# A graph layer with decaying neighbour weights: another order of the steps, and normalisation of two chunks during the loading

### What is the reference?

```python
support = input @ weight                       # 4096 x 64
mask = (adj != 0).astype(support.dtype)        # 4096 x 4096
rank = jnp.cumsum(mask, axis=1)
deg = rank[:, -1:]
k = jnp.minimum(deg, 100.0)
pos = rank - (deg - k)
w = mask * jnp.where(pos > 0, 0.5 ** (k - pos), 0.0)
h = x + w @ support + bias
m, v = mean(h, axis=-1), var(h, axis=-1)
out = (h - m) / sqrt(v + 1e-05)
```

### What was edited?

The steps follow a list in which chunks 0 and 1 come more often in the middle, so that their last steps are 115 and 125 of 0 to 131; chunks 2 and 3 end at 130 and 131. The loads are laid out in that order, in pieces of four steps (2 MB, 16 KB to a partition), with pieces of two at both ends and eight of one step at the last; the ring keeps 20 slots of one step. Chunk 0 is copied, turned, squared and scaled between later steps, chunk 1 partly so. Squares are taken by ACT from the turned sums in PSUM; their sums over 64 features are six halving adds on Pool for chunks 0 and 1 and a reduction on DVE for 2 and 3, in place of matmuls. The power -0.5 on Pool gives the scale of chunks 0 to 2; chunk 3 keeps root and reciprocal.

```diff
+def _schedule(blocks):
+    left = [blocks - 1] * 4
+    steps = []
+    def take(*chunks):
+        for c in chunks:
+            steps.append((left[c], c))
+            left[c] -= 1
+    for n in range(12):
+        take(0, 1, 2, 3)
+    for n in range(3):
+        take(0, 1, 0, 2, 3)
+    for n in range(2):
+        take(0, 1, 0, 2, 1, 3)
+    while left[0] >= 0:
+        take(0, 1, 2, 3)
+    while left[1] >= 0:
+        take(1, 2, 3)
+    while left[2] >= 0:
+        take(2, 3)
+    return steps
+
+def _pieces(steps):
+    sizes = [2, 2] + [4] * ((steps - 4 - 20) // 4) + [2] * 4 + [1] * 8
...
-    RING = 10
+    SLOTS = 20
-    WRING = 6
+    WRING = 8
+    SINGLES = STEPS - 8
+    COPY = 5
+    TURN = 7
+    SQUARE = 6
+    NORM = 12
+    final = [max(s for s in range(STEPS) if sched[s][1] == c) for c in range(CH)]
...
# sync
-            for m in range(PIECES):
-                if m >= RING:
-                    sp.wait_ge(marked, CH + m - RING + 1)
...
+            for n, (first, size) in enumerate(pieces):
+                if first + size - SLOTS > CH:
+                    sp.wait_ge(marked, first + size - SLOTS)
+                slot = (first - CH) % SLOTS
+                sp.dma_start(adj_sb[:, slot:slot + size].rearrange("p s e -> p (s e)"),
+                             adj[(first - CH) * P * C:(first - CH + size) * P * C].rearrange("(p e) -> p e", p=P)
+                             ).then_inc(adj_in[n % ARRIVALS], 16)
+            for n, c in enumerate((0, 1, 3, 2)):
+                sp.wait_ge(normed, n + 1)
                 sp.dma_start(out_rows[:, :, c * TC // 2:(c + 1) * TC // 2, :], y[:, c]).then_inc(out_done, 16)
...
# gpsimd
-            gp.tensor_tensor(sq[:, 0], hT[:, 0], hT[:, 0], ALU.mult).then_inc(squared_pool, 1)
+            for c in range(2):
+                tiles = slice(c * TC, (c + 1) * TC)
+                pool.wait_ge(squared, c + 1)
+                for n in range(6):
+                    w = D >> n + 1
+                    if n > 0:
+                        pool.wait_ge(summed_pool, 6 * c + n)
+                    gp.tensor_tensor(sq[:, tiles, 0:w], sq[:, tiles, 0:w], sq[:, tiles, w:2 * w],
+                                     ALU.add).then_inc(summed_pool, 1)
...
+                gp.tensor_scalar(var[:, tiles], sq[:, tiles, 0], 1.0 / D, EPS, ALU.mult,
+                                 ALU.add).then_inc(varied_pool, 1)
+                pool.wait_ge(varied_pool, c + 1)
+                gp.tensor_tensor(rstd[:, tiles], var[:, tiles], mhalf[:], ALU.pow).then_inc(powered, 1)
+            tiles = slice(2 * TC, 3 * TC)
+            pool.wait_ge(varied, 1)
+            gp.tensor_tensor(rstd[:, tiles], var[:, tiles], mhalf[:], ALU.pow).then_inc(powered, 1)
# tensor
+            for s in range(1, STEPS + LAG):
+                if s < STEPS:
+                    count(s)
                 if s >= LAG:
                     product(s - LAG)
                 if RES0 <= s < RES0 + 8 * CH and s % 8 == 0:
                     residual((s - RES0) // 8)
...
+                for c in range(2):
+                    if s == final[c] + TURN:
+                        turn(c)
             turn(2)
...
             turn(3)
# scalar
+            def square(c):
+                act.wait_ge(turned, c + 1)
+                nc.scalar.activation(sq[:, c * TC:(c + 1) * TC, :].rearrange("p (n h) d -> p n h d", h=2), h_ps[c],
+                                     ACT.Square).then_inc(squared, 1)
             for s in range(STEPS):
                 weigh(s)
+                for c in range(2):
+                    if s == final[c] + SQUARE:
+                        square(c)
+            act.wait_ge(multiplied, final[2] + 1)
+            nc.scalar.activation(hT[:, 2], sums[:, 2], ACT.Identity, bias=bias_c[:, 0:1]).then_inc(copied_act, 1)
+            square(2)
+            square(3)
+            act.wait_ge(varied, 2)
+            nc.scalar.activation(root[:], var[:, 3 * TC:], ACT.Sqrt, scale=0.25).then_inc(rooted, 1)
# vector
+            for s in range(CH, SINGLES, 2):
+                mark(s, 2)
+                carry(s)
+                carry(s + 1)
...
+                if s == (final[0] + COPY) // 2 * 2:
+                    copy(0)
+            for s in range(SINGLES, STEPS):
+                mark(s, 1)
+                carry(s)
+                if s == final[0] + NORM:
+                    norm(0)
+                if s == final[1] + COPY:
+                    copy(1)
...
             v.tensor_scalar(weights[(STEPS - 1) % WRING][:, H:], bits[:, (STEPS - 1) % 2, H:], start[:, 0:1], 0.0, ALU.add,
                             ALU.max).then_inc(weighed_dve, 1)
+            copy(3)
+            norm(1)
+            sum_squares(2)
+            sum_squares(3)
+            tiles = slice(3 * TC, 4 * TC)
             dve.wait_ge(rooted, 1)
...
+            norm(3)
+            norm(2)
```

More of the change, by code:

```diff
@@ L3 @@
 from contextlib import ExitStack
+def _schedule(blocks):
[17 more added lines that the diff above has]
+        take(2, 3)
+    assert left == [-1] * 4
+    return steps
+def _pieces(steps):
+    sizes = [2, 2] + [4] * ((steps - 4 - 20) // 4) + [2] * 4 + [1] * 8
+    firsts = [4 + sum(sizes[:n]) for n in range(len(sizes))]
+    assert firsts[-1] + 1 == steps
+    return list(zip(firsts, sizes))
 def gnn_decay_resnorm_kernel(nc: bass.Bass, xwb: bass.AP, adj: bass.AP, adj_last: bass.AP, out: bass.AP):
@@ L36, in gnn_decay_resnorm_kernel @@
     PIECE = 2 * C
-    PIECES = FULL * N // PIECE
-    RING = 10
+    SLOTS = 20
+    ARRIVALS = 16
     MRING = 4
-    WRING = 6
+    WRING = 8
     LAG = 2
@@ L43, in gnn_decay_resnorm_kernel @@
     WARM = 14
-    HALVED = PIECES - 2
+    SINGLES = STEPS - 8
[3 more added lines that the diff above has]
+    NORM = 12
+    sched = _schedule(NB)
+    pieces = _pieces(STEPS)
+    final = [max(s for s in range(STEPS) if sched[s][1] == c) for c in range(CH)]
+    before, after = {}, {}
+    for s, (b, c) in enumerate(sched):
+        if b < NB - 1:
+            before[s] = max(e for e in range(s) if sched[e][1] == c)
+            after[before[s]] = s
+    assert final == [115, 125, 130, 131]
     RES0 = 64
@@ L68, in sem @@
             return ctx.enter_context(nc.semaphore(name))
-        adj_sb = [sb(f"adj_sb{n}", [P, PIECE], fp32) for n in range(RING)]
+        adj_sb = sb("adj_sb", [P, SLOTS, C], fp32)
         last_sb = sb("last_sb", [P, C], fp32)
@@ L89, in gnn_decay_resnorm_kernel @@
         start = sb("start", [P, 1], fp32)
-        sq = sb("sq", [P, CH, H], fp32)
-        quarters = sb("quarters", [P, 2], fp32)
-        eps = sb("eps", [P, 1], fp32)
+        sq = sb("sq", [P, TILES, D], fp32)
+        ss = sb("ss", [P, TILES], fp32)
         var = sb("var", [P, TILES], fp32)
[L94 to L97, removed]
+        mhalf = sb("mhalf", [P, TC], fp32)
+        root = sb("root", [P, TC], fp32)
+        inverse = sb("inverse", [P, TC], fp32)
+        other = sb("other", [P, TC], fp32)
+        std = sb("std", [P, TC], fp32)
         rstd = sb("rstd", [P, TILES], fp32)
@@ L104, in gnn_decay_resnorm_kernel @@
         h_ps = [sums[:, c].rearrange("p (n h d) -> p n h d", h=2, d=D) for c in range(CH)]
-        ss_ps = bits[:, 0, 0:TILES]
         w_sb, bias_sb = xT_sb[:, WCOL:WCOL + D], xT_sb[:, WCOL + D:WCOL + D + 1]
@@ L110, in gnn_decay_resnorm_kernel @@
         x_in = [sem(f"x_in{n}") for n in range(2)]
-        half_in = [sem(f"half_in{n}") for n in range(4)]
         last_in = sem("last_in")
-        adj_in = [sem(f"adj_in{n}") for n in range(RING)]
+        adj_in = [sem(f"adj_in{n}") for n in range(ARRIVALS)]
         pool_step = sem("pool_step")
@@ L118, in gnn_decay_resnorm_kernel @@
         w_zero = sem("w_zero")
-        quarters_done = sem("quarters_done")
+        mhalf_done = sem("mhalf_done")
         warm_zero = sem("warm_zero")
@@ L131, in gnn_decay_resnorm_kernel @@
         copied = sem("copied")
-        squared_act, squared_pool = sem("squared_act"), sem("squared_pool")
+        copied_act = sem("copied_act")
+        squared = sem("squared")
         turned = sem("turned")
@@ L138, in gnn_decay_resnorm_kernel @@
         multiplied = sem("multiplied")
+        summed_pool, varied_pool = sem("summed_pool"), sem("varied_pool")
         summed = sem("summed")
+        varied = sem("varied")
+        powered = sem("powered")
         rooted = sem("rooted")
         stepped = sem("stepped")
-        normed, normed_act = sem("normed"), sem("normed_act")
+        normed = sem("normed")
         out_done = sem("out_done")
@@ L194, in _ @@
             gp.memset(ident[:], 0.0).then_inc(ident_done, 1)
-            gp.memset(quarters[:], 0.0).then_inc(quarters_done, 1)
-            gp.memset(eps[:], EPS / 4).then_inc(quarters_done, 1)
+            gp.memset(mhalf[:], -0.5).then_inc(mhalf_done, 1)
             pool.wait_ge(ident_done, 1)
@@ L199, in _ @@
                              pattern=[[-1, P]], channel_multiplier=1).then_inc(ident_done, 1)
[L200 to L205, removed]
```

(95 more changed lines are left out.)

### What does the profiler show before the change?

One profiled execution on the slowest core, in us unless ns is written; L12 is line 12 of the kernel. 1 busy time (PEld: TensorE's weight loads), 2 busy tenths in 40 slices (PEclk: granted clock), 3 DMA queues, 4 the chain that ended last, 5 costly groups with the idle time before them and its releaser, 6 DMA issues.

```text
span 187.1 us, 3858 instructions
## 1 busy us (share of the span) xinstructions
PE 173.1 (93%) x1434; PEld 85.4 (46%) x1434; DVE 148.4 (79%) x242; ACT 151.6 (81%) x152; POOL 4.1 (2%) x27
## 2 busy tenths in 40 slices
PE   7979999999999999999999999999999999999960
PEld 2756664444434444443353535445554444444750
DVE  4889999999989887877787876958877778886641
ACT  3389999888889888888595969969998889888521
POOL 6000000000000000000000000000000000001000
PEclk9999999999999999999999999999999999999965
DMA  5999999999999999999999999999999999960006
GB/s 185 432 426 424 419 422 420 419 420 420 412 420 427 415 426 422 417 419 422 417 424 424 420 415 422 422 419 424 415 419 420 420 422 415 414 266 3 0 0 224
DMA packets 11040, 70.03 MB, mean 374 GB/s; under 512 B 1168, under 2 KB 2192, under 8 KB 3088
## 3 DMA queue, kind: packets, MB, share of 16 engines
q1 hardware_dynamic: 10752, 69.55, 90.1%
q10 hardware_dynamic: 272, 0.26, 0.4%
HBM read 68.76 MB, written 1.05 MB: 373 GB/s over the span
## 4 chain that ended last, share of the span: by engine, by line
DMA 64%; PE 20%; DVE 8%; SPq 3%; ACT 1%; issue 1%; DVEq 0%
DMA adj_sb<-in_adj_dram 64%; PE sums L255 8%; PE bits L239 6%; DVE marks L387 5%; PE sums L222 3%; SPq L156 2%; PE bits L269 2%; ACT weights L331 1%; DVE marks L393 1%; PE sums L262 1%; DVE y L471 1%; DVE rest L406 0%; DVEq L60 0%; SPq L151 0%; SPq L150 0%
## 5 line engine op out<-in xcount | busy, mean ns | idle before, releaser
L331 ACT ACTIVATE weights<-bits,start 128x1024 int16<-128x1024 f32 x128 | 139.2, 1111 | 19.0 <-PE bits L239 18.9
L255 PE MATMUL sums<-weights,parts 128*64 128x512 bf16 x792 | 107.7, 379 | 0.1
L387 DVE TENSOR_SCALAR marks<-adj_sb 128x2048 bf16<-128x2048 f32 x62 | 75.8, 1222 | 13.6 <-DMA adj_sb<-in_adj_dram 13.2
L239 PE MATMUL bits<-marks,rule 128*64 128x512 bf16 x528 | 80.3, 383 | 6.3 <-DVE marks L393 1.8
L255 PEld LDWEIGHTS sums<-weights,parts 128*64 128x64 bf16 x792 | 45.8, 110 | 39.9 <-ACT weights L331 0.9
L393 DVE TENSOR_SCALAR marks<-weights 1x1024 int16<-1x1024 int16 x128 | 49.4, 412 | 12.1 <-ACT weights L331 4.2
L239 PEld LDWEIGHTS bits<-marks,rule 128*64 128x64 bf16 x528 | 27.0, 109 | 48.0 <-DVE marks L393 26.9
L321 ACT ACTIVATE support<-sums,scale 128x512 f32<-128x512 f32 x4 | 2.8, 688 | 6.1 <-PE sums L216 6.1
L222 PE MATMUL sums<-xT_sb,centre 64*64 64x512 f32 x16 | 7.6, 1039 | 0.0
L274 PE MATMUL bits<-warm 128*128 128x512 bf16 x14 | 5.0, 533 | 1.3 <-DVE warm L409 1.3
L206 POOL TENSOR_TENSOR sq<-hT 128x512 f32<-128x512 f32 x1 | 1.0, 1039 | 167.8 <-DVE hT L444 167.8
(11 more groups left out here) (52 smaller groups left out, 34.1 us busy)
## 6 DMA issues: line engine op xcount, KB each, us to landing
adj_sb<-in_adj_dram SPq DMA_DIRECT2D x62, 1024.0 KB, 23.6
adj_sb<-in_adj_dram SPq DMA_DIRECT2D x4, 512.0 KB, 22.4
out_dram<-y SPq DMA_DIRECT2D x3, 256.0 KB, 2.4
xT_sb<-in_xwb_dram SPq DMA_DIRECT2D x1, 571.5 KB, 5.6
xT_sb<-in_xwb_dram SPq DMA_DIRECT2D x1, 526.0 KB, 3.8
last_sb<-in_adj_last_dram SPq DMA_DIRECT2D x1, 512.0 KB, 4.6
out_dram<-y ACTq DMA_DIRECT2D x1, 256.0 KB, 3.0
```

Of the source, the lines that this page charges most:

```text
L239: last = mm(bits[rows, s % 2, lo:lo + H], rule[:, rows], marks[s // 2 % MRING][:, m:m + H], start=True, stop=True)
L255: last = mm(sums[h * D:(h + 1) * D, c], parts[:, k, u, a], w[:, h * H:(h + 1) * H], start=(b == NB - 1 and a == 0), stop=(b == 0 and a == ...
L331: nc.scalar.activation(weights[s % WRING][:, 0:width], bits[:, s % 2, 0:width], ACT.Relu, bias=b0[:, 0:1]).then_inc(weighed, 1)
L387: v.tensor_scalar(marks[n % MRING][:], adj_sb[m % RING][:], 0.0, None, ALU.not_equal).then_inc(marked, 1)
```

### How fast was the old version?

| what | value |
|---|---|
| median of 3 runs | 188.87 us |
| the profiled execution, by its own time | 189.19 us |
| its span in the profile | 187.1 us |
| PE busy | 173.1 us, 93% |
| ACT busy | 151.6 us, 81% |
| DVE busy | 148.4 us, 79% |
| POOL busy | 4.1 us, 2% |
| bytes moved | 70.03 MB, mean 374 GB/s |
| the chain that ended last, DMA | 64% |

### What did the forecast say?

Adjacency loading was taken to bound the kernel for most of its time; gains of 0.5 (rows), 0.9 (tail) and 0.5 us (outputs) against 0.7 us later made about minus 1.2 us: 187.6 us, range 185.4 to 189.8.

### Faster or slower?

New time over old: 1.0209, so slower.

The kernel after the change takes 192.75 us (median of 4 runs, 192.31 to 193.22); the ratio to the kernel before is 1.0209, with a 95% interval of 1.0177 to 1.0242. The profiled execution took 193.22 us, its span is 191.5 us: 4.4 us more than the 187.1 us of before. By the medians it is 3.9 us more; the profiled execution is the longest of the four.

What follows compares the result with a forecast made beforehand.

Steps and rivals of the forecast that it cites:

- the two-step return of chunks 2 and 3: Last steps: chunks 2 and 3 return every two steps; with chunk 1's copy and chunk 0's norm in DVE's order, 0.7 us later.
- the new order: Last steps: the order, with chunk 1's copy and chunk 0's norm among DVE's last steps, was to cost 0.7 us.
- Pool's chain: Tail, chunk 1: six halving adds from 256 down to 8, a scale and a power on Pool, about 2.4 us by estimate.
- the wait: Tail: DVE stands waiting for Pool's halvings, scale and power until 177.4, before norm, reductions and small steps.
- the end shrinks: Tail after the last product: final norms end near 182.5, 0.9 us earlier; two outputs in place of four give another 0.5 us.
- The way to a slower time: Tail: Pool's small steps cost double and inserted work delays the last eight steps by 2 us, giving 190 us; slower had 0.26.
- The longer rows: Adjacency loading: longer rows gain only what the engines lose between rows, given 0.5 us.
- short rows at the start moved no slower: Start of loading: 4 KB rows moved no slower than the 8 KB rows after them, the ground for giving 0.5 us.

### Why was the prediction wrong?

**The main cause.** The change was forecast to take 187.6 us and took 192.75. The loss is two waits of DVE for Pool's scale (2.43 us for chunk 0, 3.79 us for chunk 1), placed in DVE's order ahead of work that was due. With the scaling of chunk 0 alone moved behind the last copy the kernel took 189.63 us; with that of chunk 1 alone moved behind the reductions, 189.88 us; with both moved, 187.13 us: 5.6 us less than the change, and 1.0% faster than the kernel before. Nothing else was altered.

**The term that was left out: what the scaling of chunk 0 waits for.** The prediction counted it among the work that sits in DVE's order among the last steps, and gave 0.7 us for it and the copy of chunk 1 together with the two-step return of chunks 2 and 3. It asked when Pool would be done for chunk 1, and never for chunk 0. Pool was done with chunk 0 at 169.38 us, 2.8 us after the carry of step 127 had started, and the carry of step 128, which stood behind the scaling and which the next count needs, came late: PE stood 2.57 us and ACT 3.15 us for it. The last count started 3.80 us later than before. With that scaling moved away it started only 0.11 us later. The difference of 3.69 us has two parts: the carry of step 128 came 2.80 us earlier (168.00 in place of 170.80), and from the count behind it to the last one it took 4.06 us in place of 4.95. These 0.89 us are the granted clock of PE, which was 0.67 between 170 and 174 us, behind PE's wait, and 1.00 with the scaling moved. The prediction had no term for either part.

**A term that was about right: the new order.** The 0.7 us for the order, the copy of chunk 1 and the scaling of chunk 0 fits the order and the copy alone: with both scalings moved and rows of 8 KB as before, the last count came 0.84 us later than in the kernel before. With the longer rows it was 0.31 us.

**The term that was mis-sized: Pool's chain.** The prediction worked from one multiplication of 512 elements in 1.04 us and gave 2.4 us for six halving adds, a scale and a power. For chunk 1, with DVE idle or in one copy, it took 4.6 us: adds 2.57, scale 0.20, power 1.66, and the gaps. The prediction doesn't split its 2.4 us, but both kinds of step were above what sizes give. At 1.04 us for 512 elements, the 504 elements of the six adds would take about 1.0 us, by estimate; the smallest add, of 8 elements, still took 0.21 us. A power of the same 8 elements took eight times as long. DVE therefore stood for 3.79 us at a place where the prediction had about 1.5 (from the end of chunk 3's copy, near 175.9 by its own times, to 177.4).

**What was seen but not used.** The prediction did see that DVE would stand waiting for Pool with two reductions and the small steps behind it, and booked the wait in the sum. It was right that the end shrinks when that time is filled: with both scalings moved, from the last product to the end it took 9.5 us in place of 12.07. That its 187.13 us lies near the forecast is no hit: it is a kernel with another order on DVE than the one forecast. The way to a slower time that the prediction named came in both its halves: Pool's small steps at double cost (4.6 us for 2.4), and the last steps later through the inserted work. It put that delay at 2 us; it was 3.80, and its 190 us fell short of 192.75.

**The longer rows.** They were given 0.5 us, on the ground that short rows at the start moved no slower. That ground was wrong: between 60 and 100 us the rate was 420 GB/s with 8 KB rows and 428 with 16 KB rows. The start is no fair place to compare, since with rows of 8 KB throughout it was 425 GB/s between 8 and 20 us and 420 from 20 to 140 us. That the 0.5 us was about right all the same is luck: cutting the rows back to 8 KB, with both scalings moved, cost 0.6 us, because with the faster loading PE sets the pace from 87 us on, and most of the gain stays in the ring.

### What carries over to other kernels?

Work put into the gaps of a busy engine is priced by what it waits for, not only by its length: DVE took its instructions in order here, so a wait of 2.4 us in a spare place held up everything behind it, above all the carry that the next count needed. Put such work behind the last thing that others need of this engine, or behind work that is ready; two moved lines here turned 2.1% slower into 1.0% faster than before. Before counting on an idle engine, take the time of each kind of operation from a row of that kind, and look at what else that engine's chain holds.

### What did the runs show of the hardware that was not expected?

Some of Pool's operations took up to 3.8 times as long beside DVE's marks. The groups of Pool, shapes kept apart, for chunk 0 (from the third add on, while DVE carries and marks) and for chunk 1 (DVE idle or in a single copy), in the kernel after (busy us, mean ns | idle before):

```profile
L255 POOL TENSOR_TENSOR sq<-sq 128x64 f32<-128x64 f32 x1 | 1.0, 984 | 0.1
L255 POOL TENSOR_TENSOR sq<-sq 128x32 f32<-128x32 f32 x1 | 1.0, 972 | 0.1
L255 POOL TENSOR_TENSOR sq<-sq 128x256 f32<-128x256 f32 x1 | 0.7, 724 | 159.2 <-ACT sq L390 159.2
L255 POOL TENSOR_TENSOR sq<-sq 128x128 f32<-128x128 f32 x1 | 0.5, 457 | 0.1
...
L255 POOL TENSOR_TENSOR sq<-sq 128x8 f32<-128x8 f32 x1 | 0.2, 207 | 0.1
```

```profile
L255 POOL TENSOR_TENSOR sq<-sq 128x256 f32<-128x256 f32 x1 | 0.7, 719 | 10.0 <-ACT sq L390 10.0
L255 POOL TENSOR_TENSOR sq<-sq 128x128 f32<-128x128 f32 x1 | 0.5, 461 | 0.1
L255 POOL TENSOR_TENSOR sq<-sq 128x64 f32<-128x64 f32 x1 | 0.3, 323 | 0.1
L255 POOL TENSOR_TENSOR sq<-sq 128x32 f32<-128x32 f32 x1 | 0.3, 255 | 0.1
```

The same add of 64 elements took 984 ns in the one place and 323 ns in the other, that of 32 elements 972 and 255 ns: 0.66 and 0.72 us more, about one mark (0.67 us). The adds of 256 and 128 elements took the same in both places; for chunk 0 DVE stood idle during the first, and the second began at 164.00, just before DVE's carry at 164.09. The power of 8 elements took 1.66 us while DVE stood waiting for it, and 2.59 us in the kernel with both scalings moved, where DVE marked and carried beside it:

```profile
168.35 2.59 POOL L261 TENSOR_TENSOR rstd<-var,mhalf 128x8 f32<-128x8 f32 x1
168.54 0.68 DVE L424 TENSOR_SCALAR marks<-adj_sb 128x1024 bf16<-128x1024 f32 x1
```

The Trainium skill, in GPSIMD Engine Reference, section 1 (Specifications), says that Pool shares its SBUF interfaces with VectorE and that the two contend in some of DVE's instructions. These rows fit it, though no run here took DVE's marks away alone.

After the gap of 2.57 us on PE the granted clock was 0.67 between 170 and 174 us in the kernel after, a mix of 1.2 and 2.4 GHz, and a count took 1.04 to 1.06 us instead of 0.62. In the kernel with the scaling of chunk 1 alone moved, the same gap of 2.57 us was followed by a clock of 1.00:

```profile
170.00:174.00 4.00, 2.72 (x24) 1.22 (x26) 3.64 (x8) 2.04 (x2) 0.00 (x0) 1.00 0.19 66
```

From the first count after the gap to the last count it was 4.95 us in the one and 4.06 us in the other, so some 0.9 us of the profiled 4.4 us is the clock's. It is not a difference of the two kernels: the kernel after took 193.07 and 193.22 us at a mean granted clock of 0.973 and 0.974, and 192.31 and 192.43 us at 0.983; the other took 190.49 to 190.69 us in three of its ten runs, at 0.974 to 0.980, and 189.59 to 190.03 us in seven, at 0.987 to 0.990. Where the lower clock fell is seen in the two profiled executions alone, and what decides it, the runs don't show.
